# Latent columns cut to what a tile can see, keys and values spread by ScalarE, one GpSimd part, one branch for the weights' flag

## Chip, cores and metric

One core of one Trainium2 chip. The metric is the device time of one execution in microseconds; the median of three runs is given.

## The reference

A post-norm transformer layer over two sequences of 1024 tokens, width 128, in fp32:

```
x1  = layernorm(x + attn(x)) ;  out = layernorm(x1 + ffn(x1))
attn: Q, K, V = x@wq, x@wk, x@wv            16 heads of 8
      local  = softmax over the 32 keys (j > i, j <= i + 32) of a window of 2 x 32, in blocks of 32 queries
      GK, GV = mean over 16 tokens of x@wgk, x@wgv    64 latents a sequence, 8 heads of 8
      lmask: latent n is seen by token s if n <= s // 16
      remote = softmax(GQ.GK / sqrt 8, lmask) @ GV @ r_out_w
      out = (sigmoid(Q.gate_local) * local + sigmoid(Q.gate_remote) * remote) @ w_out
ffn : h = silu((x@w1.T) * s1) * ((x@w2.T) * s2)       128 -> 512
      h = gelu((h@h1.T) * t1);  h = gelu((h@h2.T) * t2)   512 -> 512
      (h@w3.T) * s3                                   512 -> 128
```

The FFN's weights are ternary (times 8 here), so in the split below their low parts are zero; the kernel handles any weights.

## The kernel before

The 2048 tokens are 16 tiles of 128 (t = 0 to 15, eight a sequence, `TPB`), in 4 groups of 512 (g). One instruction list a engine is written out by hand in `ORDER`: each engine works through its own list, in order, and waits on semaphores. An entry `kind.t` names a function and a tile, a group or an FFN batch.

Per group TensorE makes projections (`proj.q/k/v/gq/gkv/zr`). Their copies out of PSUM: `out.qa` (ScalarE, four copies, each masked to one head by a per-partition scale), `out.qt`, `out.gq`, `out.zr` (ScalarE), `out.k` (VectorE, one operation that writes kc for both halves of lanes), `out.v` (VectorE, four transposes of 32 partitions each, into vx, whose other places are cleared once at the start), `out.gk`, `out.gv` (VectorE). GpSimd's `front.k` carries the last key block over to the next group and waits for the last scores of the group before.

Per tile, in this order of data: `scores` (TensorE), `fold`, `max`, `sub` (VectorE), `th`, `exp` (ScalarE), `sum`, `recip`, `fac` (VectorE), `norm` (GpSimd), `turn` (VectorE), `part` (GpSimd: the 32 folded probabilities of a query go to the previous or to the current key block, by a mask each), `pv` (TensorE). The latent path beside it: `lscores` (four mask products and four score products), `lmax`, `lsub`, `lexp`, `lsum`, `lrecip`, `lnorm`, `lturn`, `lpv`, `remp`, `rem`, `rmt`. Then `comb`, `y`, `res`, `stats`, `aggr`, `eps` (VectorE), `rstd`, `x1_rows` (GpSimd), `x1_turn` (TensorE), `x1_hi` (ScalarE), `x1_lo` (VectorE). `latents(t)` is the number of latent columns that a tile works on: 32 in the first four tiles of a sequence and 64 in the last four.

The FFN runs in 8 batches of two tiles, `ffn.f.stage.m`. Each operand is split in a high part (ScalarE's `hi`) and a low part (GpSimd's or VectorE's `lo`); a result is w_hi x hi + w_hi x lo. `close` adds the products of w_lo only if the weights have a low part: a flag, reduced from all weights (`split`, `check`, `sums`, `flag`), is read once into a register of TensorE's sequencer, and each of 72 calls of `close` branches on it (L1163). With these weights the flag is 0 and no such product runs. The ScalarE functions need tables: exp, silu and gelu have one each (copies and tanh need none of their own), and each change from one to another is a load.

Lines that the steps below touch: latents L93, vx cleared L505, front L508, part L543 to L551, lnorm L560, qa L597, out.k L748 to L757, out.v L758 to L770, lmax L815, lturn L870, scores L1040, lscores L1066 to L1088, products L1147 to L1159, close L1161 to L1170.

## Time and profile before

| | |
|---|---|
| median of 3 runs | 211.04 us (210.32 to 212.86) |
| the profiled execution | 211.69 us, its span 209.8 us |
| busy, share of the span | PE 181.5 us (87%), DVE 163.5 (78%), ACT 161.1 (77%), POOL 165.7 (79%) |
| granted TensorE clock, mean | 0.966 |

PE is TensorE's products, PEld its weight loads, DVE VectorE, ACT ScalarE, POOL GpSimd. Busy is the time in which at least one instruction of the engine ran; neighbouring instructions overlap, so durations add up to more than it. The ends of matmuls are modelled: how fast TensorE goes is read from starts, not from durations.

### The profile page before, as it was taken

What the parts mean: (1) busy time and instruction counts of PE and PEld (TensorE: products, weight loads), DVE (VectorE), ACT (ScalarE), POOL (GpSimd) and SP (SyncE); (2) the same over time, 40 slices, a digit from 0 to 9 for tenths busy, and PEclk for the clock granted to TensorE, in tenths of its full rate; (3) what the DMA queues carried; (4) which work ended last, traced back from release to release, by engine and by line L of the source; (5) the groups of instructions that cost most, each with busy time, mean ns of one, the idle gap of its engine ahead of it and who ended that gap; (6) DMA issues with size and microseconds to landing.
All of it is one profiled execution on the core that took longest, in us unless ns stands there. A gap on an engine that the chain in (4) does not pass through costs nothing.

```text
span 209.8 us, 5651 instructions
## 1 busy us (share of the span) xinstructions
PE 181.5 (87%) x1997; PEld 151.8 (72%) x1997; DVE 163.5 (78%) x448; ACT 161.1 (77%) x314; POOL 165.7 (79%) x162
## 2 busy tenths in 40 slices
PE   0876985776799999999999999999999979999960
PEld 0434754564688777989778987889989969889850
DVE  2179899998789899999988899989686586254663
ACT  2483268775479999987999896988999888899550
POOL 7048579987849899999899897999999999964211
PEclk9997999999589999999999999999999999999996
DMA  4980050010001000000000002000000010001011
GB/s 128 366 326 2 0 151 4 3 52 3 0 0 55 5 3 0 3 3 2 5 3 0 3 3 77 3 0 3 5 3 3 2 28 3 27 3 30 25 28 50
DMA packets 6481, 7.38 MB, mean 35 GB/s; under 512 B 688, under 2 KB 5168, under 8 KB 6192
## 3 DMA queue, kind: packets, MB, share of 16 engines
q1 hardware_dynamic: 6448, 6.93, 10.2%
q8 instruction: 22, 0.36, 0.8%
q14 instruction: 11, 0.09, 0.2%
HBM read 5.88 MB, written 1.05 MB: 33 GB/s over the span
## 4 chain that ended last, share of the span: by engine, by line
PE 49%; POOL 14%; issue 6%; DVE 6%; ACT 2%; DMA 1%; POOLq 0%; DVEq 0%; ACTq 0%
PE ring L1153 17%; PE ring L1157 10%; PE ring L1169 6%; POOL h_lo L536 6%; PE side L1107 3%; PE lscores_ps L1081 3%; PE scores_ps L1061 3%; POOL prT L551 3%; POOL rs L523 2%; PE side L1121 2%; PE side L1139 2%; POOL pr L558 1%; DVE fin L971 1%; POOL x L571 1%; DVE vx L769 1%
## 5 line engine op out<-in xcount | busy, mean ns | idle before, releaser
L536 POOL TENSOR_TENSOR h_lo<-hf,h_hi 128x512 fp32r<-128x512 f32 x42 | 53.7, 1287 | 9.7 <-ACT h_hi L658 9.4
L1153 PE MATMUL ring<-h_hi,w_hi 128*128 128x256 f32 x288 | 49.2, 291 | 1.6 <-ACT h_hi L658 1.3
L551 POOL TENSOR_TENSOR prT<-pT,cst 128x512 f32<-128x512 f32 x32 | 40.7, 1282 | 2.7 <-DVE pT L868 2.0
L1153 PEld LDWEIGHTS ring<-h_hi,w_hi 128*128 128x128 f32 x288 | 38.9, 188 | 4.8 <-ACT h_hi L658 1.7
L1157 PE MATMUL ring<-h_lo,w_hi 128*128 128x256 f32 x216 | 37.7, 280 | 0.2 <-POOL h_lo L536 0.2
L680 ACT ACTIVATE hf<-ring,sc 128x256 f32<-128x256 f32 x64 | 27.3, 473 | 9.6 <-PE ring L1169 9.4
L658 ACT ACTIVATE h_hi<-hf 128x512 fp32r<-128x512 f32 x48 | 30.0, 629 | 1.8 <-DVE hf L930 1.3
L1157 PEld LDWEIGHTS ring<-h_lo,w_hi 128*128 128x128 f32 x216 | 30.6, 188 | 0.8 <-DVE h_lo L938 0.4
L523 POOL TENSOR_TENSOR rs<-ve,negh 128x1 f32<-128x1 f32 (+1 forms) x24 | 14.5, 610 | 12.9 <-DVE ve L966 10.0
L1061 PE MATMUL scores_ps<-kc,qa 64*128 64x128 f32 x256 | 19.6, 294 | 1.6 <-ACT th L627 1.6
L529 POOL TENSOR_TENSOR w_lo<-hf,w_hi 128x2048 fp32r<-128x2048 f32 (+2 forms) x4 | 12.8, 3207 | 10.2 <-ACT w_hi L701 10.2
L1061 PEld LDWEIGHTS scores_ps<-kc,qa 64*128 64x128 f32 x256 | 16.3, 195 | 5.9 <-ACT th L627 4.3
L558 POOL TENSOR_TENSOR pr<-pr,fac 128x512 f32<-128x512 f32 x16 | 16.8, 1051 | 4.5 <-DVE fac L846 3.8
L930 DVE SCALAR_TENSOR_TENSOR hf<-ring,sc,silu 128x256 f32<-128x256 f32 x32 | 14.9, 477 | 6.6 <-PE ring L1169 3.7
L1036 PE MATMUL ring<-xT,wp 128*128 128x512 f32 x24 | 14.2, 692 | 6.0 <-DMA xT<-x_cols 6.0
L669 ACT ACTIVATE silu<-ring,sc 128x256 f32<-128x256 f32 x32 | 14.7, 473 | 5.7 <-PE ring L1169 5.4
L1153 PE MATMUL ring<-x_hi,w_hi 128*128 128x256 f32 x64 | 15.6, 327 | 2.3 <-DVE x_lo L979 1.3
L1169 PE MATMUL ring<-h_lo,w_hi 128*128 128x256 f32 x72 | 15.0, 280 | 0.0
L680 ACT ACT_TABLE_LOAD x11 | 14.1, 1283 | 0.2
L1081 PE MATMUL lscores_ps<-gkc,gqa 128*128 128x128 f32 (+1 forms) x64 | 14.2, 344 | 0.0
L597 ACT ACTIVATE qa<-ring,cst 128x512 f32<-128x512 f32 x16 | 9.6, 686 | 5.8 <-PE ring L1036 5.8
L1169 PE MATMUL ring<-x_lo,w_hi 128*128 128x256 f32 x64 | 14.0, 301 | 0.0
(99 smaller groups left out, 429.1 us busy)
## 6 DMA issues: line engine op xcount, KB each, us to landing
hf<-ffn_w SPq DMA_DIRECT2D x2, 1024.0 KB, 8.5
xT<-x_cols SPq DMA_DIRECT2D x4, 256.0 KB, 4.7
xr<-x_rows SPq DMA_DIRECT2D x4, 256.0 KB, 4.1
out<-fin SPq DMA_DIRECT2D x8, 128.0 KB, 2.0
hf<-ffn_w SPq DMA_DIRECT2D x1, 512.0 KB, 5.5
wp<-proj_w SPq DMA_DIRECT2D x1, 384.0 KB, 5.1
cst<-consts SPq DMA_DIRECT2D x1, 293.0 KB, 5.5
hf<-ffn_w SPq DMA_DIRECT2D x1, 256.0 KB, 2.9
```

Source lines behind the costliest of these rows:

```text
L523: pool.tensor_tensor(rec, power, negh[:, 0:n], ALU.pow).then_inc(sem(signal), 1)
L536: pool.tensor_tensor(h_lo[stage][:, c, x], hf[stage][:, c, x], h_hi[stage][:, c, x].bitcast(F32), ALU.subtract).then_inc(sem(f"lo{stage}_r ...
L551: pool.tensor_tensor(prT[t % 2][:, :, :, h, :].rearrange("p c b q -> p (c b) q"), pT[t % 2][:, :, :, :].rearrange("p c b q -> p (c b) q"), ...
L558: pool.tensor_tensor(r, r, fac[:, :].unsqueeze(2).to_broadcast([P, BPT * NC, W]), ALU.mult).then_inc(sem("norm_ready"), 1)
L658: act.activation(h_hi[stage][:, c, x], hf[stage][:, c, x], ACT.Copy).then_inc(sem(f"hi{stage}_ready"), 1)
L680: act.activation(hf[stage][:, m, 0:n], bank(use)[:, x:x + n], ACT.Gelu, scale=s_h[stage - 1][:, m:m + 1]).then_inc(sem(f"hidden{stage}_rea ...
L930: dve.scalar_tensor_tensor(out=hf[0][:, j, h * HN:(h + 1) * HN], in0=bank(("ab", f, m))[:, HN:2 * HN], scalar=sc[:, M + j:M + j + 1], in1= ...
L1061: mm = pe.matmul(scores_ps[:, k, 128 * b:128 * b + 128], qa[r, w, :, :].rearrange("p a q -> p (a q)"), keys, start=(b == 0 and not first), ...
L1081: mm = pe.matmul(lscores_ps[:, 2 * k:2 * k + 2, :, 0:n].rearrange("p b c n -> p (b c) n"), gqa[:, w, :, :].rearrange("p a q -> p (a q)"), ...
L1153: pe.matmul(o, w_hi[w][:, c], hi[k], start=(start and k == 0), stop=False, skip_group_check=True)
L1157: pe.matmul(o, w_hi[w][:, c], lo[k], start=False, stop=False, skip_group_check=True)
L1169: mm = pe.matmul(o, w_hi[w][:, cols[-1]], lo[-1], start=False, stop=True, skip_group_check=True)
```

## The change

- `latents(t)` is 8 x (t % 8 + 1): 8, 16, ... 64 columns. The mask of `lscores` covers the last 8 columns alone, in one product for all four blocks. `lpr` is cleared behind the columns in use (two memsets at the start in place of those of vx, two more, `lzero`, ahead of tiles 8 and 9), since `lturn` still moves blocks of 32.
- `out.k` goes to ScalarE: two copies with a per-partition scale. `out.v` is one VectorE transpose of 128 partitions into a new buffer `vt`, and `out.vx` on ScalarE spreads it over the heads in four copies with a per-partition 0/1 scale, which write the zeros too.
- `part` does both halves in one GpSimd operation on twice the elements, the input broadcast.
- TensorE's list behind `flag.0` stands in the program twice, under one branch on the flag each: without the products of w_lo, and with them.
- All four lists are written anew. 256 entries of ScalarE become 264, 404 of VectorE 400, 154 of GpSimd 140, TensorE keeps 249. In TensorE's list, ahead of the first FFN entry, there are now ten more: proj.gkv.2, proj.gq.2, proj.q.2, proj.zr.2, scores.7, lscores.7, lpv.4, rem.4, pv.3, y.3. The pieces around it, and the starts of the others:

```diff
-LATW = NL + 2 * (S // W - 1)
+CL = P // CHUNK
+LATW = BPT * CL
...
 def latents(t):
 
-    return GL * ((t // GT) % GPB + 1)
+    return CL * (t % TPB + 1)
+
+
+def latent_blocks(t):
+
+    return -(-latents(t) // 32)
...
-    u = np.arange(LATW) - 2 * (S // W - 1)
-    c[:, C_LAT:C_LAT + LATW] = np.where(u[None] <= (q[:, None] // CHUNK), 0.0, NEG)
+    b, u = np.divmod(np.arange(LATW), CL)
+    c[:, C_LAT:C_LAT + LATW] = np.where(u[None] <= 2 * b[None] + q[:, None] // CHUNK, 0.0, NEG)
...
     "PE": (
-        "proj.q.0 proj.gq.0 proj.k.0 proj.v.0 scores.0 proj.gkv.0 lscores.0 proj.zr.0 scores.1 lscores.1 proj.gq.1 "
-        "proj.q.1 scores.2 lscores.2 lpv.0 proj.k.1 rem.0 pv.0 lscores.3 scores.3 proj.gkv.1 lpv.1 y.0 lscores.4 "
-        "rem.1 scores.4 pv.1 lscores.5 lpv.2 proj.v.1 rem.2 y.1 pv.2 scores.5 lpv.3 y.2 lscores.6 proj.zr.1 "
-        "x1_turn.0 flag.0 rem.3 x1_turn.1 scores.6 ffn.0.0.0 ffn.0.0.1 ffn.0.0.2 pv.3 ffn.0.0.3 y.3 x1_turn.2 "
-        "proj.gq.2 scores.7 ffn.0.1.0 lpv.4 ffn.0.1.1 lscores.7 x1_turn.3 ffn.0.1.2 rem.4 ffn.0.1.3 proj.gkv.2 "
...
+        "proj.q.0 proj.gq.0 proj.k.0 proj.gkv.0 scores.0 lscores.0 proj.v.0 scores.1 proj.gkv.1 lscores.1 scores.2 "
+        "proj.zr.0 proj.k.1 lscores.2 proj.q.1 scores.3 lpv.0 lscores.3 proj.gq.1 rem.0 pv.0 scores.4 proj.gkv.2 "
+        "lpv.1 lscores.4 proj.v.1 rem.1 lpv.2 y.0 pv.1 scores.5 proj.zr.1 lscores.5 proj.gq.2 rem.2 y.1 lpv.3 pv.2 "
+        "lscores.6 proj.q.2 scores.6 rem.3 y.2 x1_turn.0 lscores.7 proj.zr.2 lpv.4 pv.3 scores.7 y.3 x1_turn.1 "
+        "rem.4 flag.0 ffn.0.0.0 proj.k.2 lpv.5 ffn.0.0.1 pv.4 ffn.0.0.2 ffn.0.0.3 rem.5 lpv.6 proj.v.2 y.4 scores.8 "
+        "lscores.8 pv.5 x1_turn.2 ffn.0.1.0 ffn.0.1.1 proj.gkv.3 x1_turn.3 ffn.0.1.2 scores.9 y.5 ffn.0.1.3 rem.6 "
...
     "ACT": (
-        "out.qa.0 out.qt.0 out.gq.0 split.0 split.1 th.0 exp.0 lexp.0 out.zr.0 th.1 exp.1 lexp.1 check.0 remp.0 "
...
+        "out.qt.0 out.qa.0 out.k.0 out.gq.0 split.0 split.1 th.0 exp.0 lexp.0 check.0 split.2 th.1 exp.1 out.vx.0 "
+        "lexp.1 th.2 exp.2 out.zr.0 split.3 out.qt.1 lexp.2 remp.0 out.qa.1 out.k.1 th.3 exp.3 out.gq.1 remp.1 "
+        "lexp.3 remp.2 th.4 exp.4 check.1 lexp.4 check.2 check.3 out.zr.1 remp.3 out.vx.1 th.5 out.qt.2 exp.5 "
...
     "DVE": (
-        "out.k.0 pool.x0.0 out.v.0 fold.0 out.gk.0 max.0 out.gv.0 sub.0 lmax.0 pool.x.0 lsub.0 sum.0 lsum.0 recip.0 "
...
+        "pool.x0.0 out.gv.0 out.gk.0 fold.0 lmax.0 max.0 lsub.0 sub.0 out.v.0 pool.x.0 sum.0 fold.1 recip.0 lsum.0 "
+        "fac.0 max.1 lmax.1 out.gv.1 sub.1 lsub.1 turn.0 lrecip.0 sum.1 fold.2 out.gk.1 max.2 recip.1 sub.2 lsum.1 "
...
     "Pool": (
-        "front.k.0 split.0 split.1 norm.0 lnorm.0 part.0.0 part.0.1 norm.1 lnorm.1 part.1.0 part.1.1 norm.2 "
...
+        "front.k.0 split.0 norm.0 split.1 lnorm.0 norm.1 front.k.1 lnorm.1 part.0 norm.2 part.1 lnorm.2 split.2 "
+        "split.3 lnorm.3 norm.3 part.2 lnorm.4 rstd.0 norm.4 x1_rows.0 part.3 part.4 rstd.1 x1_rows.1 norm.5 "
...
+        vt = sb("vt", [P, GN // W, NC, HD])
...
             for i in range(2):
-                pool.memset(vx[i][:, :, :, :, :], 0.0).then_inc(sem("vx_zero"), 1)
+                pool.memset(lpr[i][:, :, :, :], 0.0).then_inc(sem("lpr_zero"), 1)
...
-            def part(t, h):
+            def part(t):
 
                 pool.wait_ge(sem("pT_ready"), t + 1)
                 if t == 0:
                     pool.wait_ge(sem("cst_in"), 16)
                 if t >= 2:
                     pool.wait_ge(sem("pv_done"), t - 1)
-                m = cst[:, (C_PREV, C_CUR)[h]:(C_PREV, C_CUR)[h] + W].unsqueeze(1).to_broadcast([P, NC * BPT, W])
-                pool.tensor_tensor(prT[t % 2][:, :, :, h, :].rearrange("p c b q -> p (c b) q"),
-                                   pT[t % 2][:, :, :, :].rearrange("p c b q -> p (c b) q"), m, ALU.mult).then_inc(sem("prT_ready"), 1)
+                shape = [P, NC * BPT, 2, W]
+                m = cst[:, C_PREV:C_PREV + 2 * W].rearrange("p (h q) -> p h q", h=2).unsqueeze(1).to_broadcast(shape)
+                pool.tensor_tensor(prT[t % 2][:, :, :, :, :].rearrange("p c b h q -> p (c b) h q"),
+                                   pT[t % 2][:, :, :, :].rearrange("p c b q -> p (c b) q").unsqueeze(2).to_broadcast(shape), m,
+                                   ALU.mult).then_inc(sem("prT_ready"), 1)
...
+            def latent_zero(t):
+
+                pool.wait_ge(sem("lprT_ready"), t - 1)
+                pool.memset(lpr[t % 2][:, :, :, latents(t):NL], 0.0).then_inc(sem("lpr_zero"), 1)
...
+                elif name == "k":
+
+                    wait_full(act, ("k", g))
+                    if g == 0:
+                        act.wait_ge(sem("cst_in"), 16)
+                    act.wait_ge(sem("k_front"), g + 1)
+                    for c in range(2):
+                        act.activation(kc[:, c, 1:1 + GN // W, 1:1 + W], bank(("k", g))[:, :].rearrange("p (b j) -> p b j", j=W), ACT.Copy,
+                                       scale=cst[:, C_KM + c:C_KM + c + 1]).then_inc(sem("kc_ready"), 1)
...
+                elif name == "vx":
+
+                    act.wait_ge(sem("vt_ready"), g + 1)
+                    if g >= 2:
+                        act.wait_ge(sem("pv_done"), GT * (g - 1) + 1)
+                    for a in range(NA):
+                        act.activation(vx[g % 2][:, :, :, a, :], vt[:, :, :, :], ACT.Copy,
+                                       scale=cst[:, C_ONE + HD * a:C_ONE + HD * a + 1]).then_inc(sem("vx_ready"), 1)
...
-                if name == "k":
-
-                    wait_full(dve, ("k", g))
-
-                    dve.wait_ge(sem("k_front"), g + 1)
-                    n = GN // W
-                    dve.tensor_tensor(kc[:, :, 1:1 + n, 1:1 + W],
-                                      bank(("k", g))[:, :].rearrange("p (b j) -> p b j", j=W).unsqueeze(1).to_broadcast([P, 2, n, W]),
-                                      cst[:, C_KM:C_KM + 2].unsqueeze(2).unsqueeze(3).to_broadcast([P, 2, n, W]),
-                                      ALU.mult).then_inc(sem("kc_ready"), 1)
-                elif name == "v":
+                if name == "v":
 
 
 
                     wait_full(dve, ("v", g))
-                    if g == 0:
-                        dve.wait_ge(sem("vx_zero"), 2)
-                    elif g >= 2:
-                        dve.wait_ge(sem("pv_done"), GT * (g - 1) + 1)
-                    for a in range(NA):
-                        r = slice(32 * a, 32 * a + 32)
-                        dve.transpose(vx[g % 2][r, :, :, a, :],
-                                      bank(("v", g))[r, :].rearrange("p (b c d) -> p b c d", c=NC, d=HD)).then_inc(sem("vx_ready"), 1)
+                    if g >= 1:
+                        dve.wait_ge(sem("vx_ready"), NA * g)
+                    dve.transpose(vt[:, :, :, :].rearrange("p b c d -> p b (c d)"),
+                                  bank(("v", g))[:, :].rearrange("p (b x) -> p b x", x=W)).then_inc(sem("vt_ready"), 1)
...
             def latent_subtract(t):
                 n = latents(t)
+                if t % TPB < 2:
+                    dve.wait_ge(sem("lpr_zero"), 2 * (t // TPB) + t % TPB + 1)
                 dve.wait_ge(sem("lmax_ready"), t + 1)
...
                 n = latents(t)
-                for b in range(BPT):
-                    u = 2 * (S // W - 1) - 2 * ((t % TPB) * BPT + b)
-                    m = maskb[:, 64 + u:64 + u + n].unsqueeze(1).to_broadcast([P, LC, n])
-                    pe.matmul(lscores_ps[:, b, :, 0:n], idb[:, :], m, start=(b == 0), stop=False, skip_group_check=True)
+                m = maskb[:, 64:64 + LATW].rearrange("p (b l) -> p b l", l=CL).unsqueeze(2).to_broadcast([P, BPT, LC, CL])
+                pe.matmul(lscores_ps[:, :, :, n - CL:n], idb[:, :], m, start=True, stop=False, skip_group_check=True)
                 for k in range(BPT // 2):
...
             def close(outs, w, hi, lo):
 
-                with pe.If(general[0] != 0):
+                if exact:
                     for o, cols in outs:
                         for k, c in enumerate(cols):
...
+            split = 1 + list(work_of("PE")).index(("flag", 0))
+            exact = False
+            for kind, *at in islice(work_of("PE"), split):
                 do[kind](*at)
+
+            with pe.If(general[0] == 0):
+                for kind, *at in islice(work_of("PE"), split, None):
+                    do[kind](*at)
+            exact = True
+            with pe.If(general[0] != 0):
+                for kind, *at in islice(work_of("PE"), split, None):
+                    do[kind](*at)
 
...
```

## Rows read from the trace of the kernel before

**Rows 1.** Busy time by stretch: span in us, its length, busy us (instructions) by engine

```profile
core 0: us, PE busy (x) PEld busy (x) DVE busy (x) ACT busy (x) POOL busy (x), PEclk, DMA share, GB/s
16.20:53.70 37.50, 27.44 (x321) 19.13 (x321) 35.49 (x98) 22.40 (x46) 30.77 (x26) 0.94 0.10 30
53.70:60.00 6.30, 6.11 (x63) 5.71 (x63) 4.49 (x11) 2.77 (x7) 4.45 (x5) 0.57 0.00 0
60.00:180.00 120.00, 117.74 (x1409) 102.32 (x1408) 103.12 (x281) 108.16 (x210) 112.03 (x110) 1.00 0.04 10
180.00:204.40 24.40, 21.63 (x169) 20.04 (x168) 11.96 (x41) 19.16 (x39) 11.15 (x12) 1.00 0.08 22
204.40:209.80 5.40, 0.31 (x2) 0.07 (x2) 1.99 (x9) 0.00 (x0) 0.69 (x1) 0.64 0.17 49
```

**Rows 2.** The chain that ended last (start, us, what), and the branches' group

```profile
47.78 0.86 PE ring L1022 x2
...
60.30 1.09 PE scores_ps L1061 x16
...
64.56 0.92 PE lscores_ps L1081 x4
...
86.04 0.53 PE lscores_ps L1081 x4
...
87.63 0.60 PE side L1107 x40
...
188.84 0.35 PE ring L1157 x3
189.19 0.24 PE ring L1169 x2
...
L1163 PEldq COMPARE_BRANCH  x72: 200/207/338, 53.9 to 203.1; - x72
```

**Rows 3.** Timeline from 8 to 17 us: start, us, engine, line, what

```profile
8.04 2.42 ACT L597 ACTIVATE qa<-ring,cst 128x512 f32<-128x512 f32 x4 [5.83 <-PE ring L1036]
...
10.34 0.61 ACT L604 ACTIVATE qt<-ring 128x512 f32<-128x512 f32 x1
...
11.52 1.23 DVE L754 TENSOR_TENSOR kc<-ring,cst 128x1024 f32<-128x1024 f32 x1 [3.07 <-issue]
...
13.25 2.93 DVE L769 STREAM_TRANSPOSE vx<-ring 32x512 f32<-32x512 f32 x4
...
16.21 0.68 DVE L796 COPY_PREDICATED scores_ps<-cst,scores_ps 128x496 f32<-128x496 int32 x1
```

**Rows 4.** Timeline from 48 to 54 us, around the first FFN product

```profile
48.92 0.28 DVE L989 TENSOR_REDUCE flag_max<-ring 1x1 f32<-1x128 f32 x1 [0.52 <-PE ring L1218]
...
50.26 0.80 POOL L571 TENSOR_SCALAR x<-xr,mv,rs 128x128 f32<-128x128 f32 x1
50.28 2.94 DVE L769 STREAM_TRANSPOSE vx<-ring 32x512 f32<-32x512 f32 x4
50.54 0.46 PE L1132 MATMUL side<-remp,row 128*128 128x128 f32 x2 [1.65 <-issue]
...
53.45 0.28 DVE L979 TENSOR_TENSOR x_lo<-side,x_hi 128x128 fp32r<-128x128 f32 x1
...
53.89 0.77 PE L1153 MATMUL ring<-x_hi,w_hi 128*128 128x256 f32 x2 [1.25 <-DVE x_lo L979]
```

**Rows 5.** Groups of instructions by form: count, busy us, mean ns, idle before

```profile
L815 DVE TENSOR_REDUCE lmx<-lscores_ps 128x8 f32<-128x512 f32 x8 | 5.3, 666 | 0.0
...
L815 DVE TENSOR_REDUCE lmx<-lscores_ps 128x8 f32<-128x256 f32 x8 | 3.3, 410 | 0.4 <-PE lscores_ps L1081 0.4
...
L680 ACT ACT_TABLE_LOAD x11 | 14.1, 1283 | 0.2
...
L551 POOL TENSOR_TENSOR prT<-pT,cst 128x512 f32<-128x512 f32 x32 | 40.7, 1282 | 2.7 <-DVE pT L868 2.0 <-PE side L1107 0.7
L558 POOL TENSOR_TENSOR pr<-pr,fac 128x512 f32<-128x512 f32 x16 | 16.8, 1051 | 4.5 <-DVE fac L846 3.8
...
L529 POOL TENSOR_TENSOR w_lo<-hf,w_hi 128x1024 fp32r<-128x1024 f32 x1 | 2.4, 2383 | 9.1 <-ACT w_hi L701 9.1
```

More of the change, by code:

```diff
@@ L578, in _ @@
             do = {"front": front, "split": split_w, "lo": split_h, "rstd": first_rstd, "rstd2": second_rstd,
-                  "part": part, "norm": normal, "lnorm": latent_normal, "x1_rows": x1_rows}
+                  "part": part, "norm": normal, "lzero": latent_zero, "lnorm": latent_normal, "x1_rows": x1_rows}
             for kind, *at in work_of("Pool"):
```

18 lines of the change are left out of this document (9 added, 9 removed), and 153 rows, old and new, of the table ORDER.

## Prediction

> **What bounds the kernel now.** I read the span by stretches first [rows 1]. From 60 to 180 us TensorE is busy 117.7 of 120 us, and from 180 to 204.4 it is busy 21.6 of 24.4 us, while no other engine is above 94% in the first and 79% in the second. So behind the first FFN product the time is TensorE's own work. Ahead of that, from 16.2 to 53.7 us, TensorE is busy only 27.4 of 37.5 us and VectorE 35.5: there VectorE's softmax work sets the pace, with GpSimd (30.8) close to it and ScalarE (22.4) not. From 204.4 us on, a chain of small steps of VectorE, GpSimd and the last store ends the span, 5.4 us that the change leaves alone. I therefore split the span at the first FFN product, which starts at F = 53.89 us [rows 4]: end = F + 155.9 us, and ask what the change does to F and what it takes out of TensorE's work behind F.
>
> The profiled execution took 211.69 us for a span of 209.8 (1.89 around it), and the median of the runs, 211.04, lies 0.65 below it. So a span becomes a forecast by adding 1.24.
>
> **TensorE behind F.** The new order puts more attention work ahead of `ffn.0.0.0`: scores.7 (1.09 us), lscores.7 (0.92), pv.3 (0.60), lpv.4 (taken as 0.6, like pv), rem.4 and y.3 (two products each, at some 0.1 a product: 0.4 together), the projections q, gq and zr of group 2 (0.86 each as zr shows: 2.6) and its gkv (ten small products, taken as 0.6) [rows 2]. That is 6.8 us less behind F. The latent scores of tiles 8 to 15 get cheaper: one mask product of 64 columns instead of four of 64 or 128. A product of 256 columns steps at 0.35/3 = 0.118 us [rows 2], so 128 columns are 0.06 and 64 are 0.03 (an estimate by columns), and three fewer for eight tiles save 3 x (4 x 0.06 + 4 x 0.03) = 1.1. The score products went from 0.53 to 0.92 us from 32 to 64 latents [rows 2], 0.012 a latent; tiles 12 to 14 now carry 24, 16 and 8 fewer: 0.6. Below 32 latents (tiles 8 to 10) it may go on falling, another 0.6, or the weight load may be the floor; I take the floor. Sum behind F: 6.8 + 1.1 + 0.6 = 8.5 us, up to 9.1.
>
> The 72 branches on the weights' flag take 0.207 us each on TensorE's sequencer [rows 2], 14.9 us if all were exposed. They are not: one stands between the pieces at 188.84 and 189.19, and 188.84 + 0.35 = 189.19, so the closing product follows without a gap. The queue ahead of the array covers them while it is full. Removing them is worth 0 to 2 us; I take 0.5, for the places where TensorE has just waited and has nothing queued. If the cover were gone the cost would have been a branch each time; it is not gone in any steady piece.
>
> **VectorE ahead of F.** Between fold.0 and x1_lo.1 its list gains eight 512-element operations (fold.6, max.6, sub.6, sum.5, sum.6, turn.4, pool.x.1 and the single out.v.0) at 0.67 [rows 5] = 5.4; six latent ones (lmax.6, lmax.7, lsub.6, lsum.5, lsum.6, lturn.4) of 48 to 64 latents, between 0.41 and 0.67, say 0.62 = 3.7; eight small ones at 0.25 = 2.0. Together 11.1. It loses out.k.1 (1.2, as out.k.0 [rows 3]), four small ones (1.0), three of out.v.1's four transposes (2.93 for four, 0.73 left: 2.2), and 248 latent columns: tiles 0 to 5 carry 24, 16, 8, 0, 24, 16 fewer latents, over max and subtract, and over the sums of tiles 0 to 4, at (0.67 - 0.41)/32 = 8 ns: 2.0. Net +4.7 us in durations. Neighbouring operations overlap by some 0.07 us each, so the 17 further ones give back 1.2: +3.5 busy, 39.0 us, and with the 2.0 us of idle as before, 41.0.
>
> Its start moves the other way. Today fold.0 waits at 16.21 us for kc and the four transposes of out.v.0 (11.52 to 16.2) [rows 3]. Now ScalarE makes qt and qa (8.04 to about 11.0), then two kc copies. The key's spread on ScalarE is not in this trace: the nearest row is qa, 2.42 for four, 0.61 a step; 1.2 to 1.4 for two. So kc is ready at 12.5, scores.0 ends at about 13.9 and fold.0 starts at 14.0. x1_lo.1 ends at 14.0 + 41.0 = 55.0. The flag's reduction now stands behind x1_lo.1 in VectorE's list and `flag.0` right ahead of the FFN in TensorE's; from the start of that reduction to TensorE's next product it took 50.54 - 48.92 = 1.6 us [rows 4]. By VectorE F becomes 56.6.
>
> **GpSimd ahead of F.** Up to x1_rows.1 its list gains norm.4 (1.05 [rows 5]) and lnorm.4 (0.7 by elements), saves 0.7 in the narrower lnorm.0 to lnorm.2, and does five whole parts instead of seven halves. A half is 1.28 us, so a whole is at most 2.56; a two-input subtraction of the same 1024 elements is 2.38 [rows 5]. With 2.5: 12.5 - 9.0 = +3.5. Net +4.6, and its first split starts 1.3 us later behind the two kc copies. x1_rows.1 ended at 51.06 [rows 4]; with all of its 6.7 us of idle kept it ends at 57.0, and 2.6 us of turn, x1_hi, x1_lo and flag give F = 59.6; with half of the idle used, 56.3. front.k.1 now waits for scores.3 with lnorm.1 and part.0 queued behind it, which speaks against using it all. **F = 57.5**, between the two paths, bounds 56 to 60.
>
> **ScalarE.** Ahead of F it gains kc.0, kc.1, vx.0, vx.1 (12 copies), qa.2, gq.2, qt.2, zr.2 (at most 10) and exp.6, lexp.6: 24 x 0.61 = 14.6, onto 22.4 busy. That fills 37 of about 41 us: hidden, but barely. A vx copy writes runs of 8 elements through a per-partition scale; from below it is 0.61 (a step of qa), from above I allow 0.73 (a step of the transposes that write the same pattern now [rows 3]); either is inside the cover. Behind F it gains 12 copies and loses those 12 entries, a wash, and by the lists of functions the new order has 24 table loads instead of 29: 5 x 1.28 = 6.4 us less [rows 5]. The wait added on VectorE (lsub on the cleared part of lpr) is for two memsets at the very start and two small ones ahead of tiles 8 and 9; nothing is late by them. The memset of lpr replaces a longer one of vx while GpSimd waits for weights. SP's queue: x_cols(2) waits for proj.v.0, which now comes after lscores.0, near 17 us, far ahead of its use.
>
> **Sum.** 57.5 + 155.9 - 8.5 - 0.5 = 204.4 us of span, 205.6 us as a time, 2.6% less.
>
> **Rivals.** (1) The remainder gets denser than counted. Behind F, VectorE has some 19 us less than now (in all kc 4.9, three quarters of the vx transposes 8.6, latent columns 4.6, with about as much ahead of F as before), GpSimd 11 (norm.5, norm.6, lnorm.5, lnorm.6 and part.5 go ahead of its first lo, the rest is narrower), ScalarE 6, so most of the 2.3 us (60 to 180) and 2.8 us (180 to 204.4) that TensorE idles could go: minus 3 to 4.5, 201.5. Against it: the last batches' waits are a chain of their own.
> (2) ScalarE is the new front bound. It is idle 15.1 of 37.5 us, but in pieces, waiting for VectorE. If only half can be filled, 14.6 - 7.5 = 7 us come onto F: 60.9 + 146.9 = 207.8, time 209.0. For it: th sits behind the long copies, and the next scores wait for th.
> (3) Slower: the nested broadcast of the single part runs slower on GpSimd than the plain halves. No row shows such a form. At 4.0 us instead of 2.5, five parts put 7.5 on F, and eleven behind it put 16.5 on an engine that loses 11 us there: 5.5 more than it has now, so 57.5 + 7.5 + 146.9 + 5.5 = 217.4, time 218.6. It decides from about 3.8 us each. Against it: the two-input forms of 512 and 1024 elements take 2.1 to 2.5 ns an element, in place, broadcast or plain [rows 5].
> (4) The branch that skips TensorE's second copy of the program at the end is slow. TensorE has 5.4 us after its last product; only what lasts longer shows, and a stall of 8 us would give 207.0, time 208.2. No row shows a far branch, so the chance is small.
>
> The Trainium skill, Runtime: NRT & Kernel Launch, Instruction fetch mechanics, says that a taken branch out of the prefetched window stalls on a fetch; no run here shows it so far.
>
> TensorE's granted clock was 0.57 of full speed from 53.7 to 60 us, that is mostly its 1.2 GHz level, behind the loosely filled front [rows 1]. The work there would have been 2 to 3 us shorter at 2.4 GHz. The Trainium skill, TensorE: Matmul & The Clock Gate, Part 1, calls the low level the default that activity lifts; by it a fuller front could spare this fall and a longer pause for the flag could repeat it. I leave the fall where it is; either way is inside the range.
>
> **How the numbers follow.** Forecast 0.50 (203.5 to 208), rival 1 0.15, rival 2 0.20, rival 3 0.10, rival 4 0.05. A measurement here tells no less than about 2%: below 206.8 is faster, above 215.3 slower. Faster: 0.42 of the forecast, 0.15, and 0.03 of rival 2: 0.60. Slower: 0.10. Same: 0.30. Range with rivals 1, 2 and 4: 201 to 211.
>
> **What would show it.** F at 56 to 60; VectorE's sum down by 15 to 20 us, ScalarE's up by 6 to 10 with 24 table loads, GpSimd's down by 5 to 9; 16 parts of 2.4 to 2.6 us; TensorE busy over 97% from 60 us on; vx copies under 0.75 us. Wrong if F passes 62, if TensorE idles in the middle for ScalarE, or if a part takes over 3 us.

## The result, and the profile after

The changed kernel takes 210.45 us (median of 20 runs, 208.25 to 213.32) against 211.13 us (20 runs, 210.27 to 212.86) of the kernel before: ratio 0.9943, 95% interval 0.9917 to 0.9969. That is a gain of 0.6%, where 2.6% was forecast, though the time lies inside the forecast range of 201 to 211. Ratios, here and below, leave out runs marked slow (over 1.5% above the fastest of the same kernel, here five of the changed kernel's 20), so they are not the quotient of the two medians, which is 0.9968 here. The profiled execution took 209.71 us for a span of 207.9. It lies 0.74 us below its median and the one before (211.69) 0.56 us above, so the two profiles stand 1.9 us apart and the medians 0.7.

The stretches of the changed kernel, in the order and form of [rows 1], and then the same cut at its own first FFN product (F = 57.33 us) and last TensorE product:

```profile
core 0: us, PE busy (x) PEld busy (x) DVE busy (x) ACT busy (x) POOL busy (x), PEclk, DMA share, GB/s
16.20:53.70 37.50, 31.40 (x374) 22.22 (x371) 33.70 (x96) 28.32 (x60) 32.18 (x23) 0.91 0.10 30
53.70:60.00 6.30, 3.62 (x12) 1.80 (x11) 5.51 (x20) 4.95 (x9) 5.58 (x6) 0.71 0.01 4
60.00:180.00 120.00, 116.29 (x1373) 103.06 (x1372) 83.36 (x251) 105.95 (x215) 106.47 (x100) 0.99 0.03 9
180.00:204.40 24.40, 18.65 (x145) 17.20 (x143) 16.20 (x50) 16.75 (x33) 10.55 (x11) 0.97 0.08 23
57.33:201.42 144.09, 137.33 (x1519) 121.55 (x1520) 99.36 (x298) 124.08 (x249) 119.01 (x110) 0.98 0.04 11
201.42:207.90 6.48, 0.28 (x2) 0.04 (x1) 2.29 (x10) 0.00 (x0) 0.69 (x1) 0.63 0.17 46
```

The kernel before, cut in the same way at its F = 53.89 (columns as above, here and in all later views by stretch):

```profile
53.89:204.43 150.54, 145.50 (x1637) 128.06 (x1638) 119.41 (x330) 130.09 (x255) 127.44 (x126) 0.98 0.04 11
204.43:209.80 5.37, 0.28 (x2) 0.04 (x1) 1.96 (x9) 0.00 (x0) 0.69 (x1) 0.64 0.17 49
```

The front got fuller for TensorE (31.40 us of 37.5 for 27.44 in [rows 1]) at a lower clock (0.91 for 0.94), which by itself makes the busy time longer. Then read the two pairs of last lines against each other. F came where it was forecast (57.33, forecast 57.5). Behind F TensorE is busy 137.33 us instead of 145.50, 8.17 less (forecast 8.5). But the stretch itself shrank by 6.45 only, because TensorE's idle time in it rose from 5.04 to 6.76 us, and the tail behind the last product grew from 5.37 to 6.5. The other engines lost work there too: VectorE 20 us, GpSimd 8, ScalarE 6.

The groups of the new operations and the table loads, by form (count, busy us, mean ns, idle before), to be read against [rows 5]:

```profile
L558 POOL TENSOR_TENSOR prT<-pT,cst 128x1024 f32<-128x1024 f32 x16 | 37.8, 2367 | 0.3 <-DVE pT L886 0.3
...
L633 ACT ACTIVATE vx<-vt,cst 128x512 f32<-128x512 f32 x16 | 10.2, 712 | 0.0
...
L619 ACT ACTIVATE kc<-ring,cst 128x512 f32<-128x512 f32 x8 | 5.1, 693 | 0.0
...
L710 ACT ACT_TABLE_LOAD x9 | 11.5, 1283 | 2.6 <-PE ring L1185 2.5
...
L699 ACT ACT_TABLE_LOAD x8 | 10.3, 1283 | 0.1
...
```

Every price is as taken: a part 2.37 us (forecast 2.5), a vx copy 0.71 (under 0.73), a kc copy 0.69 (two of them 1.39, at the upper end), 24 table loads (9 and 8 above, and 4, 2 and 1 at three more lines). So no operation failed; what failed are waits, the tail and the clock.

What TensorE waited for behind F, changed kernel (engine, line, waited for, total us, times, longest):

```profile
...
PE ring L1169 <- ACT h_hi L688: 1.3, 2, 1.1
PE ring L1169 <- DVE x_lo L997: 1.2, 1, 1.2
PE ring L1169 <- ACT hf L710: 0.9, 2, 0.6
PE side L1160 <- DVE rmt L905: 0.7, 1, 0.7
PE ring L1225 <- ACT zs L718: 0.6, 1, 0.6
PE ring L1169 <- DVE hf L948: 0.5, 1, 0.5
PE ring L1225 <- ACT hf L710: 0.4, 1, 0.4
...
```

and before:

```profile
PE ring L1153 <- ACT h_hi L658: 1.3, 2, 1.1
...
PE side L1139 <- DVE x_lo L979: 1.1, 1, 1.1
PE ring L1153 <- ACT hf L680: 0.9, 1, 0.9
...
```

The wait that ends at F itself (1.95 us in the changed kernel, 1.25 before) belongs to the front and is left out of both. The waits near the end (h_hi, zs) are the same in both. New are small ones: rmt, hf, x_lo, xr and zs's hf between 147 and 168 us, seven of 0.14 to 0.73 us, 2.9 us together. Before, that stretch has none over 0.12.

The chain of the changed kernel in the middle (start, us, what) shows one that looked like the whole answer:

```profile
141.06 0.34 DVE fin L989
...
141.41 0.40 SPq L477
...
141.86 4.03 DMA xr<-x_rows
...
145.97 0.30 DVE xr L923
```

The last load of x rows stands in SP's list behind the store of batch 0, which waits for fin.0. In the new order fin.0 comes right ahead of res.12, which needs that load, so a 4.03 us transfer stands in the chain. The prediction looked at SP's queue for x_cols(2) and not for this load.

The tail. Both fences are the DMA view of the stretch from the end of the last fin to the span's end, in 40 slices, kernel before (2.3 us) and changed kernel (3.3 us):

```profile
GB/s 0 0 0 0 0 0 0 0 0 0 0 0 0 0 0 0 134 259 313 286 286 295 286 233 161 36 0 0 0 0 0 0 0 0 0 0 0 0 0 0
...
out<-fin SPq DMA_DIRECT2D x1, 128.0 KB, 1.8
```

```profile
GB/s 0 0 0 0 0 0 0 0 0 197 0 154 271 284 278 278 173 43 0 0 6 6 12 6 12 6 12 12 25 0 0 0 0 0 0 0 0 0 0 0
...
q8 instruction: 1, 0.02, 1.8%
...
out<-fin SPq DMA_DIRECT2D x1, 128.0 KB, 2.9
```

```profile
L1250 PEldq COMPARE_BRANCH  x1: 3371/3371/3371, 201.3 to 201.3; - x1
```

The granted clock, in the two stretches of each kernel where it lies at 1.2 GHz, changed kernel:

```profile
18.60:25.60 7.00, 6.15 (x23) 3.68 (x24) 4.42 (x11) 5.29 (x12) 4.93 (x3) 0.51 0.31 104
56.20:63.20 7.00, 5.87 (x58) 3.73 (x58) 4.30 (x13) 3.54 (x7) 4.75 (x5) 0.51 0.01 4
```

before:

```profile
18.00:21.60 3.60, 3.60 (x20) 1.98 (x18) 2.88 (x7) 1.60 (x4) 2.40 (x1) 0.53 0.00 0
52.20:59.20 7.00, 5.75 (x66) 5.21 (x64) 5.50 (x12) 3.02 (x6) 5.95 (x6) 0.51 0.00 0
```

The stretch at F is as long in both. The one in the front is twice as long now (7.0 for 3.6 us). Over the runs, the mean granted clock has its median at 0.955 after the change and at 0.963 in the 33 runs of the kernel before that stand beside group 1, and the time goes with it: the changed kernel's fastest run, 208.25, has 0.968, its slowest, 213.32, has 0.941.

### The profile page after: what moved, and what is told of

It reads as the page before. It is cut to its first block, busy times and chain, and to the rows that moved or that the text cites. A ratio compares the mean times of both kernels' runs of the same rounds, so it can differ in the third digit from the quotient of the medians.

```text
span 207.9 us, 5462 instructions
## 1 busy us (share of the span) xinstructions
PE 179.0 (86%) x1949; PEld 149.9 (72%) x1949; DVE 145.4 (70%) x432; ACT 166.7 (80%) x333; POOL 158.5 (76%) x148
## 4 chain that ended last, share of the span: by engine, by line
PE 62%; ACT 15%; issue 9%; DVE 7%; DMA 4%; SPq 0%; POOLq 0%; DVEq 0%; POOL 0%; ACTq 0%
PE ring L1169 18%; PE ring L1173 10%; PE scores_ps L1079 7%; PE ring L1185 6%; PE ring L1054 5%; PE lscores_ps L1097 4%; ACT hf L710 3%; PE side L1123 3%; PE side L1137 2%; ACT qa L610 2%; ACT h_hi L688 2%; DMA xr<-x_rows 2%; PE ring L1040 2%; DMA xT<-x_cols 2%; PE side L1148 1%
## 5 line engine op out<-in xcount | busy, mean ns | idle before, releaser
L1169 PEld LDWEIGHTS ring<-h_hi,w_hi 128*128 128x128 f32 x288 | 39.4, 189 | 3.9 <-ACT h_hi L688 1.7
L558 POOL TENSOR_TENSOR prT<-pT,cst 128x1024 f32<-128x1024 f32 x16 | 37.8, 2367 | 0.3 <-DVE pT L886 0.3
L1054 PE MATMUL ring<-xT,wp 128*128 128x512 f32 x24 | 15.4, 730 | 4.7 <-DMA xT<-x_cols 4.7
L989 DVE TENSOR_SCALAR fin<-fin,mv,rs 128x128 f32<-128x128 f32 x16 | 8.4, 565 | 11.2 <-POOL rs L529 11.2
L1169 PEld LDWEIGHTS ring<-x_hi,w_hi 128*128 128x128 f32 x64 | 10.1, 196 | 7.1 <-ACT qa L610 2.2
L1185 PE MATMUL ring<-x_lo,w_hi 128*128 128x256 f32 x64 | 13.2, 289 | 0.0
```

Of the source, the lines that this page charges most:

```text
L558: pool.tensor_tensor(prT[t % 2][:, :, :, :, :].rearrange("p c b h q -> p (c b) h q"), pT[t % 2][:, :, :, :].rearrange("p c b q -> p (c b) ...
L1054: mm = pe.matmul(o[:, :], wp[:, w, :], xT[g % 2][:, :], start=True, stop=True)
L1169: pe.matmul(o, w_hi[w][:, c], hi[k], start=(start and k == 0), stop=False, skip_group_check=True)
L1185: mm = pe.matmul(o, w_hi[w][:, cols[-1]], lo[-1], start=False, stop=True, skip_group_check=True)
```

## The experiments

Three theories were put against each other. A: the queue of SP. B: TensorE's clock. C: the chain of handoffs between the engines, whatever queue and clock do. All times are medians; every kernel of one group ran on one chip beside the kernel before. In the trace of each kernel three lengths are compared: the front from the first score product (s0) to F, from F to the last product, and the tail.

**Group 1: one thing at a time, at a free clock** (the kernel before: 211.21 us).

a1, the load ahead of the first store:

```diff
+            load_x_rows(3)
             for f in range(FB):
-                if f == 1:
-                    load_x_rows(3)
                 store(f)
```

> The load of the last x rows stands ahead of the store of batch 0 in SP's list, so it starts near 114 us (x1_rows.7) and not at 141.86, behind fin.0. Theory A (a queue: res.12 waits 0.86 us for this load, and rmt.13, turn.14 and x1_lo.11 stand behind it in VectorE's list): TensorE's gaps between 147 and 168 us shrink, and the time falls by 0.9 to 2.5 us against the changed kernel, 208 to 209.5. Theory B (TensorE's clock took the gain): within 0.5 us of the changed kernel, because no clock moves. Theory C (the chain from scores to lo of the FFN units is the limit in the middle of the kernel): also within 0.5 us, and VectorE's wait for the load is gone while TensorE idles as long as before, on another wait.

Measured: 210.13 us (12 runs, 205.4 to 211.03). Eleven runs have a clock of 0.944 to 0.959 and 209.2 to 211.0 us, and the one with 0.972 took 205.4; the ratio of the medians is 0.995, for 0.997 of the changed kernel. In its trace the clock is at 1.2 GHz from 13.2 to 27.0 us and nowhere behind F, and the stretch from F to the last product is 141.2 us. That is 2.9 less than in the changed kernel, as much as 1.2 in place of 2.4 GHz costs from 57.3 to 63.2. So this run told more of theory B than of A.

a2, the branch undone:

```diff
-                if exact:
+                with pe.If(general[0] != 0):
...
-            with pe.If(general[0] == 0):
-                for kind, *at in islice(work_of("PE"), split, None):
-                    do[kind](*at)
-            exact = True
-            with pe.If(general[0] != 0):
-                for kind, *at in islice(work_of("PE"), split, None):
-                    do[kind](*at)
+            for kind, *at in work_of("PE"):
+                do[kind](*at)
```

> The changed kernel with one part undone: the flag is asked again in each of the 72 closings. The prediction priced one branch for all at a gain of 0.5 us (0 to 2), so 0 to 2 us slower than the changed kernel, some 211. If the far branch at the end or a second copy of the program costs more than the 72 short ones (the prediction's rival 4), this kernel is faster, by 1 us or more, and the time behind TensorE's last product falls from 6.5 us to the 5.4 us of before.

Measured: 209.41 us, ratio 0.9940 (0.9901 to 0.9978), no slower than the changed kernel. The tail is 5.37 us again, and the last store lands after 1.8 us, with no code load behind the last product.

a3, filler behind the flag's transpose (partitions 32 to 63 and columns 128 to 511 of the flag's bank, which nobody reads):

```diff
+                for _ in range(3):
+                    pe.matmul(bank(("flag", 0))[32:64, P:512], wp[:, 1, 0:32], wp[:, 0:3, :].rearrange("p a b -> p (a b)"), start=True, stop=True)
```

> Three products of 384 columns into unused partitions and columns of the flag's bank, issued right behind the flag's transpose, while TensorE waits for the flag (1.95 us). They compute nothing that is used. Theory B (the fall of the granted clock to 1.2 GHz from 56.3 to 63.1 us takes the gain): the clock doesn't fall there, or for less long, the work from 57.3 to 63.1 us takes 2 to 2.9 us less, and the time is 208 or below. Theories A and C: the same time as the changed kernel within 0.5 us. If the clock falls all the same, the products take twice as long and F is late by up to 1.9 us: 210 to 212.

Measured: 209.45 us, ratio 0.9910 (0.9876 to 0.9944); clock of the profiled run 0.971. The clock doesn't fall at F any more, and F to the last product takes 141.9 us. It still falls in the front (20.4 to 24.0 and 44.4 to 48.0 us). In the median this is 1.0 us less than the changed kernel, between what B expects (208 us or below) and what A and C do (within 0.5 us); the intervals of the two ratios overlap.

a4, the kernel before with the branch part alone (the diff of a2 the other way round, on the old order):

> The kernel before with the branch part alone (its order of work and all operations as they were). The prediction's value: 0 to 2 us faster than before, likeliest 0.5, that is 209 to 211, with the same clock. If the branches cover themselves wholly and the far branch costs at the end: 0 to 1 us slower, and the wait behind TensorE's last product grows from 5.4 us by that much.

Measured: 209.99 us, ratio 0.9922 (0.9880 to 0.9963). But F to the last product is 149.50 against 150.54 us with 3.5 instead of 5.3 us of it at 1.2 GHz, which alone is worth 0.9; the branches leave 0.1. The tail is 7.1 us: the store lands 3.6 us behind fin.7. But the profiled run, at 211.38 us, is the slowest of the twelve, and the mean granted clock has the same median in both kernels (0.964 and 0.963), so the clock doesn't account for the 1.2 us between the medians. Where they come from this trace can't show; the branch part's worth in the old order stays open.

**Group 2: together, and the front filled** (before: 210.72 us).

b1 is a1, a2 and a3 together:

> The changed kernel with three edits together: the last load of x rows ahead of the first store, the flag asked in each closing (no far branch at the end), and the three filler products behind the flag's transpose. If each does what the single runs showed: the store at the end lands 1.85 us behind fin.7 and not 2.9 to 4.0 (1.1 us less), the wait of res.12 is gone (0.9), and the clock doesn't fall at F (up to 2.9, by how often it would have fallen). Sum 2 to 4 us against the changed kernel: 206.5 to 208.5. If the clock then falls in the front instead, as in the run with the load moved (13.2 to 27.0 us), no more than 2: about 208.5.

Measured: 208.92 us, ratio 0.9881 (0.9829 to 0.9933). The clock fell in the front only (19.0 to 26.0, 46.4 to 50.0 us), tail 5.37.

b2 adds filler products to b1 at three places of the front:

```diff
-        "... proj.v.0 scores.1 proj.gkv.1 lscores.1 scores.2 ... rem.2 y.1 lpv.3 ..."
+        "... proj.v.0 fill.gkv.1.2 scores.1 proj.gkv.1 lscores.1 fill.zr.0.2 scores.2 ... rem.2 y.1 fill.q.2.2 lpv.3 ..."
...
+            def fill(*at):
+                use, n = tuple(at[:-1]), at[-1]
+                wait_free(pe, use)
+                for _ in range(n):
+                    pe.matmul(bank(use)[:, 0:384], wp[:, 1, :], wp[:, 0:3, :].rearrange("p a b -> p (a b)"), start=True, stop=True)
```

> The run before this one, with two more filler products (0.64 us each at 2.4 GHz) at each of three places in the front where TensorE waits 1.4 to 1.8 us: behind proj.v.0, behind lscores.1 and behind y.1. Theory B (the clock): no stretch at 1.2 GHz between 13 and 60 us, mean granted clock 0.98 or above in every run, and with it the spread of the runs shrinks to under 1 us; the time falls by 1 to 3 us more, to 204.5 to 207. If the front is bound by VectorE whatever the clock (theory C): F stays at 57 to 58 and the time at that of the run before, with only the work behind F gaining.

Measured: **204.31 us, ratio 0.9708 (0.9652 to 0.9764)**, the lowest median of this study, faster than both kernels. Its runs spread over 2.3 us at mean clocks of 0.977 to 0.993, more than the 1 us expected. Stretches of b2:

```profile
16.20:53.70 37.50, 33.15 (x396) 23.19 (x396) 36.69 (x105) 31.11 (x68) 34.46 (x26) 1.00 0.10 30
...
60.00:180.00 120.00, 116.08 (x1343) 103.81 (x1344) 83.76 (x253) 108.54 (x220) 109.34 (x101) 1.00 0.04 10
55.49:197.17 141.68, 135.47 (x1520) 120.70 (x1520) 98.92 (x299) 123.99 (x249) 119.07 (x110) 1.00 0.04 12
```

The clock is 1.00 up to the last product. The stretch behind F is as in b1 (141.7): there was nothing left to gain. The gain, 4.6 us in the medians and 4.0 in the profiled spans, came out of the front: from s0 to F 43.2 instead of 47.3 us. The places were chosen where the changed kernel's TensorE waits longest (its timeline, with the idle time and what ended it at the end of the row):

```profile
15.40 1.16 PE L1079 MATMUL scores_ps<-kc,qa 64*128 64x128 f32 x16 [1.44 <-ACT th L657]
...
19.45 2.08 PE L1079 MATMUL scores_ps<-kc,qa 64*128 64x128 f32 x16 [1.69 <-ACT th L657]
...
43.96 0.41 PE L1137 MATMUL side<-lprT,gvx 128*32 128x128 f32 x4 [1.78 <-DVE rmt L905]
```

b3, all operations of the change in the old order of work, branch in each closing (ScalarE's list, as an example of the entries put in):

```diff
-        "out.qa.0 out.qt.0 out.gq.0 split.0 split.1 th.0 exp.0 lexp.0 out.zr.0 th.1 exp.1 lexp.1 ..."
+        "out.qa.0 out.qt.0 out.k.0 out.gq.0 split.0 split.1 th.0 exp.0 lexp.0 out.zr.0 th.1 exp.1 out.vx.0 lexp.1 ..."
```

> All of the change's operations (latents, k and v spread by ScalarE, one part for both halves) in the old order of work, with the flag asked in each closing; the out.k and out.vx entries stand in ScalarE's list behind the qa of their group and ahead of their first reader. It is compared with the kernel before. In the prediction's terms it has none of the 6.8 us moved ahead of F: behind F it gains 1.7 us (masks 1.1, score columns 0.6), and F moves by the changed start and the relief of VectorE. If the new order is what brings the gain: 208 to 210. If the lists are the trouble, and the operations alone bring it: 205 to 207.5. If old lists with new operations block each other: above 212.

Measured: 228.23 us, ratio 1.0792 (1.0737 to 1.0846). With the copies put into ScalarE's old list by hand, TensorE is busy only 109.50 of the 120 us from 60 to 180. Ahead of the last product the clock is at 1.2 GHz for 34 us in six stretches (mean over the span 0.916), which is part of the loss. So this placing doesn't work; how much of the loss is the old order, how much my placing and how much the clock isn't known.

b4, a single run: TensorE waits for the last store before it jumps.

```diff
+                pe.wait_ge(sem(f"out_done{(FB - 1) % 2}"), 16 * FB // 2)
```

> The changed kernel, with TensorE waiting for the last store before it takes the far branch at its end. If the two code fetches behind TensorE's last product (16 KB each) delay the last store: the store lands 1.85 us behind fin.7, as before the change, instead of 2.9, and the far branch's own price comes behind it, 3.3 us (TensorE's drain came 3.3 us behind its last product), so the tail is about 5.1 + 3.3 = 8.4 us instead of 6.5. If the fetches have nothing to do with it: the store lands 2.9 us or more behind fin.7 here too.

Measured: 213.95 us, tail 10.5. The DMA view from the last fin to the span's end (7.3 us in 40 slices):

```profile
GB/s 0 0 0 0 0 238 292 185 3 0 0 0 0 0 0 0 90 0 90 0 0 0 0 0 0 0 0 0 0 0 0 0 0 0 0 0 0 0 0 0
...
q8 instruction: 2, 0.03, 3.0%
...
out<-fin SPq DMA_DIRECT2D x1, 128.0 KB, 1.8
```

The store lands after 1.8 us again, and the code loads (the lone digits at the right of its band) come behind it. So it is the code load that delays the store in the changed kernel. Over all kernels it holds too: the last store takes 2.9 us in the changed kernel, 3.9 in a1, 3.2 in a3, 3.6 in a4, 3.7 in c2 and 3.4 in d1, all of which have the far branch and two code loads behind the last product, and 1.8 in every kernel that has neither. How the one transfer holds up the other isn't shown. The price behind the store, from 206.4 to 211.9, is 5.4 us and not the 3.3 expected (the branch alone took 4.67).

**Group 3: the clock held, part by part** (before: 211.25 us). With filler in it, the clock is mostly held, and parts can be priced. The spread of the runs shrinks to 1.3 us in c1; in c2 it is still 4.4 us, at mean clocks of 0.974 to 0.988.

c1 is the kernel before with filler at its own waits (sfill writes into the next side bank, fill into the next ring bank; two more products stand behind the flag's transpose):

```diff
+        "... proj.gkv.0 fill.zr.0.2 lscores.0 ... scores.3 sfill.lpv.1.3 proj.gkv.1 ... rem.1 sfill.pv.1.2 scores.4 ..."
+        "... x1_turn.1 scores.6 fill.ab.0.0.2 ffn.0.0.0 ..."
```

> The control: the kernel before, with filler products of 0.64 us at the places where TensorE waits in its front: two behind proj.gkv.0, three behind scores.3, two behind rem.1, two behind the flag's transpose and two ahead of the first FFN product. Before, its clock was at 1.2 GHz from 18.0 to 21.6 and from 52.2 to 59.2 us. If holding the clock is worth as much here as in the changed kernel, the clock rises to 0.98 or more and the time falls by 3 to 4.5 us: 206.5 to 208, and the change itself is then worth 2 to 4 us at an equal clock. If the front before is VectorE's (busy 35.5 of 37.5 us) and not TensorE's, only the stretch behind F counts, 2.6 us: 208.5, and the filled change is 4 us ahead of it.

Measured: 208.35 us, ratio 0.9859 (0.9813 to 0.9904). The front from s0 to F takes 40.1 us instead of 40.7: the old front hardly depends on the clock.

c2 is the changed kernel with the filler of b2 alone:

> The changed kernel with the nine filler products alone: the far branch and the late load of x rows stay. Against the run with all edits (204.31) it should give back the last store's delay (1.1 to 2.1 us) and at most 0.9 for the wait of res.12: 205.5 to 207. If the clock is all, 204.3 to 205.

Measured: 205.25 us, ratio 0.9673 (0.9614 to 0.9731). With filler in both, the change is worth 1.9% (0.9859 less 0.9673); at a free clock it is worth 0.6%. By the medians of all runs it is 1.5% and 0.3%, the same step. The intervals of c1 and c2 don't meet. The clock isn't wholly held in c2: its median is 0.983 against 0.989 in c1, and its profiled run, 206.67 us, has 3.4 us at 1.2 GHz in the front. The stretch behind F at a clock of 1.00, before and after:

```profile
51.98:200.47 148.49, 143.49 (x1639) 125.89 (x1638) 118.78 (x329) 129.91 (x255) 126.84 (x125) 1.00 0.04 11
```

```profile
56.30:197.56 141.26, 134.91 (x1520) 120.19 (x1520) 98.59 (x298) 124.00 (x249) 119.28 (x110) 1.00 0.04 11
```

TensorE's work behind F fell by 8.58 us, almost exactly the forecast sum; its idle time rose from 5.0 to 6.35 us.

c3 is b2 with the latent part undone:

```diff
-    return CL * (t % TPB + 1)
+    return GL * ((t // GT) % GPB + 1)
...
-                pe.matmul(lscores_ps[:, :, :, n - CL:n], idb[:, :], m, start=True, stop=False, skip_group_check=True)
+                for b in range(BPT):
...
+                    pe.matmul(lscores_ps[:, b, :, 0:n], idb[:, :], m, start=(b == 0), stop=False, skip_group_check=True)
```

> The run with all edits and filler (204.31), with the latent part as before the change: 32 or 64 latents and four mask products a tile. The prediction priced it at 1.7 us of TensorE behind F and 2.0 of VectorE ahead of F. If both stand on the path: 207 to 208. If VectorE isn't what paces the filled front: 205.5 to 206.

Measured: 208.73 us, ratio 0.9878 (0.9828 to 0.9928): 4.4 us slower than b2, 3.8 in the profiled spans, of which 1.8 from s0 to F and 1.8 from F to the last product. That is what the prediction's two terms (2.0 and 1.7) say.

c4 is b2 with two operations a part, the second right behind the first in GpSimd's list:

```diff
-        "... lnorm.1 part.0 norm.2 part.1 ..."
+        "... lnorm.1 part.0.0 part.0.1 norm.2 part.1.0 part.1.1 ..."
```

> The run with all edits and filler (204.31), with each tile's part as two operations (1.28 us each, 32 in all, on GpSimd) in place of one of 2.37. GpSimd gets 0.19 us more a tile, 3 us in all, 1.0 ahead of F, and an issue more each. By the prediction, in which GpSimd is near to the path ahead of F: 0.5 to 1.5 us slower. If GpSimd has slack there: no difference (within 0.5).

Measured: 205.93 us, ratio 0.9733 (0.9679 to 0.9787), 1.6 us slower than b2, all of it ahead of F in the trace; the intervals of c4 and b2 overlap, and a stretch at 1.2 GHz from 14.2 to 17.8 us is in c4's front, which can account for up to 1.7 of the 1.8 us that the front is longer. So no gain of the single part is shown.

**Group 4: what was still open** (before: 210.97 us).

d1 is c2 with the load early (a1's diff):

> The changed kernel with the nine filler products and the last load of x rows ahead of the first store; the far branch stays. At a held clock the run with the filler alone took 205.25 us and the one with all edits 204.31. If res.12's wait for the load (0.86 us of VectorE's idle time) is on the path: 204.2 to 204.8. If it only moves to the next wait: 205.0 to 205.5. The last store should land 2.9 to 4 us behind fin.7 in either case.

Measured: 204.72 us, ratio 0.9718 (0.9669 to 0.9767).

d2 is c2 with the branch in each closing (a2's diff):

> The changed kernel with the nine filler products and the flag asked in each closing; the load of x rows stays late. If the far branch's code fetch costs 1.1 to 2.1 us at the end and the 72 short branches cost nothing: 203.5 to 204.5, with a tail of 5.4 us. If the short branches cost the 0.5 us of the prediction: 204 to 205. If they cost 2 or more: 206 or more.

Measured: 205.32 us, ratio 0.9712 (0.9667 to 0.9757).

The four kernels b2, c2, d1 and d2 are a square: load early or late, branch far or in each closing. The last two of them, each behind F and in the tail, d1 first:

```profile
54.10:195.73 141.63, 134.85 (x1520) 120.11 (x1520) 99.57 (x298) 123.98 (x249) 119.14 (x110) 1.00 0.04 11
195.73:202.79 7.06, 0.31 (x2) 0.04 (x1) 2.29 (x10) 0.00 (x0) 0.69 (x1) 0.51 0.16 42
```

```profile
55.73:197.46 141.73, 135.54 (x1520) 120.69 (x1520) 98.98 (x299) 124.10 (x249) 119.29 (x110) 1.00 0.04 12
197.46:202.83 5.37, 0.28 (x2) 0.04 (x1) 2.13 (x9) 0.00 (x0) 0.69 (x1) 0.55 0.17 49
```

| | load late | load early |
|---|---|---|
| far branch: F to last product / tail | c2: 141.3 / 7.3 | d1: 141.6 / 7.1 |
| branch each: F to last product / tail | d2: 141.7 / 5.4 | b2: 141.7 / 5.4 |

By columns theory A falls: the early load is worth nothing behind F (141.3 and 141.6 us, 141.7 and 141.7). By rows, the far branch costs 1.7 to 2.0 us in the tail, and the 72 short branches cost 0.05 to 0.5. In the medians (205.25 and 204.72 with the far branch, 205.32 and 204.31 without) a difference of that size isn't seen; they scatter by 1.0 us, and c2 has a single run of 202.98. So the tail's price is shown by the traces alone.

d3 is b2 with keys and values spread by VectorE again:

```diff
-                    dve.transpose(vt[:, :, :, :].rearrange("p b c d -> p b (c d)"),
...
+                    for a in range(NA):
+                        r = slice(32 * a, 32 * a + 32)
+                        dve.transpose(vx[g % 2][r, :, :, a, :],
...
-        "out.qt.0 out.qa.0 out.k.0 out.gq.0 ..."
+        "out.qt.0 out.qa.0 out.gq.0 ..."
...
-        "pool.x0.0 out.gv.0 ... max.3 fac.2 ..."
+        "out.k.0 pool.x0.0 out.gv.0 ... max.3 out.k.1 fac.2 ..."
```

> The run with all edits and filler (204.31), with keys and values spread by VectorE as before the change (out.k behind the first max of its group's last tile, four transposes for v in the place of one), and without the 24 copies on ScalarE. By the prediction's terms VectorE gets 2.4 us (kc.0 and kc.1) and six transposes of 0.73, 4.4 us, ahead of F, and ScalarE loses 8.8 us there: if VectorE paces the front, F goes from 55.5 to 60 to 62 and the time to 209 to 211. If ScalarE had become a bound of the front too (rival 2), part of it comes back: 206 to 208.

Measured: 221.62 us, ratio 1.0501 (1.0467 to 1.0535), 17.3 us more than b2. From s0 to F it takes 53.3 instead of 43.2 us, and 8.3 more behind. VectorE is busy 5.9 us longer ahead of F (46.99 for 41.09). The filler doesn't hold the clock here: it is at 1.2 GHz for 13.7 us in the front and 6.8 behind it. How the rest divides between the clock and lists that were written for other operations isn't known, so d3 prices no part.

## Why the prediction was wrong, by its own steps

The span forecast was 204.4 us, the profiled one 207.9, and the median lies 2.5 above that span instead of 1.24 (the last line adds to the time and not to the span):

| step | forecast | measured | adds to the time |
|---|---|---|---|
| F | 57.5 | 57.33 | -0.2 |
| TensorE's work behind F | -8.5 | -8.2 | +0.3 |
| branches | -0.5 | none to be seen here (0.05 to 0.5 in the square) | +0.5 |
| TensorE's idle time behind F | as before | 5.04 to 6.76 | +1.7 |
| tail | as before | 5.37 to 6.5 | +1.1 |
| profile to median | +1.24 | +2.5 | +1.3 |

The last line is no property of the kernel: one profiled run lay above its median and the other below. The clock doesn't account for it, since the changed kernel's profiled run has the median's clock (0.956 and 0.955).

**F.** The number was right partly by luck. With the clock held, the front from s0 to F takes 43.2 us (b2, d1, d2), and 40.1 in the filled kernel before: 3 us more. At a free clock it takes 46.1 to 47.4 against 40.7 and 41.8: 4 to 7 more. The prediction had 45.0 us between scores.0 (12.5) and F: its terms of VectorE and GpSimd were some 2 us high for a front at 2.4 GHz, and the 3 us that the clock takes there were missing. The two errors hid most of each other, and the start hid the rest: s0 came at 11.27 us instead of 12.5. The prediction had no term for TensorE in the front at all, because [rows 1] showed it idle a quarter of that stretch. But the score products, behind which VectorE waits, take 2.08 us at 1.2 GHz and 1.16 at 2.4 (19.45 and 15.40 above). That the front depends on TensorE's clock is shown by b1 and b2; that it does so through this chain is argued.

**The failed step** is the sentence that behind the first FFN product the time is TensorE's own work, with "155.9 - 8.5" as its sum: the waits and the tail were carried over unchanged, and of the clock's fall it says "I leave the fall where it is". The work term itself was right (8.2 us). Each of the other three moved against the change:

- Clock. It was low for longer in the new front, whose waits for th.0, th.1 and rmt are 1.4 to 1.8 us long: 7 us in the profiled run and 7 to 14 in a1, a2, a3, b1 and b4, against 3.6 before and 7 in a4. By the filler it costs the changed kernel 2.7% (0.9943 to 0.9673), the one before 1.4% (1 to 0.9859). The difference, 1.3 points or 2.7 us, is the larger part of the 2.0 points between forecast and measurement, with an uncertainty of some 0.8 points by the four intervals. It is shown by products that nobody reads, with every other operation and its order as they were. In the table above it hides in F. It is no further line of that sum.
- Tail. The cover of 5.4 us was read as TensorE's alone. Its jump does fit in it; but the code load that the jump starts delays the last store, which ends the span. Shown by a2, a4, b4 and the square.
- Idle time. 1.2 to 1.7 us, there with the load early and late, with either branch, at either clock. It is spread over waits of 0.1 to 0.7 us, most of them between 147 and 168 us. Which list entry makes them wasn't tried and stays open.

**The rivals.** (1) A denser remainder: the opposite came: with VectorE's 20 us less behind F, TensorE idles more there. (2) ScalarE as the front's bound: F wasn't late, and in the changed kernel's front ScalarE itself idles 2.1 us ahead of its th for VectorE. One th, the first, stands behind other work of ScalarE (two splits, 12.28 to 15.14 us). No run takes ScalarE's copies away alone, so this rests on the trace. (3) A slow part: no, 2.37 us. (4) The far branch: given 0.05, and it came in part, by another way than described. The stall is there (the branch ends 3.2 us behind the last product, inside the 5.4) and costs nothing itself; the load that it starts costs 1.1 in the profiled run, up to 2.2 in others (a1).

The Trainium skill, Runtime: NRT & Kernel Launch, Instruction fetch mechanics, says that a taken branch to a place not yet fetched makes the engine wait for a DMA fetch. The trace agrees, with a branch of 3.37 us here. The same section has the fetch use a DMA queue of the engine's own. In the trace the loads stand on a queue apart (q8, the stores are on q1), and all the same the last store takes 2.9 us beside such a load instead of 1.8.

On the clock the prediction cited the Trainium skill, TensorE: Matmul & The Clock Gate, Part 1, that the low level is the default and activity lifts it, and then gave that sentence no weight. The runs agree with it: six filler products in the front lift the mean granted clock of the profiled run from 0.968 (b1) to 0.993 (b2), and the median falls by 4.6 us.

**The claims.** Right: F in 56 to 60, the parts (2.37 us where 2.4 to 2.6 was named), the copies under 0.75, 24 table loads, VectorE down by 18 us, ScalarE up by 5.6 (just under the 6 to 10 named), GpSimd down by 7. Wrong: TensorE busy over 97% behind 60 us (96.9% to 180, 76% from there to 204.4, where its work has ended at 201.4).
